# Adjacency rows gathered onto their own node's lane after the column stream, in a graph layer on eight cores

## The chip, the cores and the metric

The kernel runs on one Trainium2 chip, on all eight of its NeuronCores (two dies, cores 0 to 3 and 4 to 7). Each core has TensorE (PE), VectorE (DVE), ScalarE (ACT), GpSimd (POOL) and SyncE (SP), 16 DMA engines, and an on-chip memory of 128 lanes (partitions). The metric is the device time of the slowest core in microseconds.

## The reference

A graph layer over 4096 nodes with 256 features each. `adj` is a 4096 x 4096 matrix of zeros and ones; nodes with a low number have many edges.

```python
A = adj + jnp.eye(N, dtype=adj.dtype)
deg = A.sum(axis=1)
dinv = jnp.where(deg > 0, jax.lax.rsqrt(deg), 0.0)
A = A * dinv[:, None] * dinv[None, :]
R = x[:SIZE_U] @ weightr          # here x is relu(layernorm(x)), SIZE_U = 2048
D = x[SIZE_U:] @ weightd
h = jnp.concatenate([R, D], axis=0)
out = leaky_relu(A @ h + bias, 0.01)
# result: x + out
```

Each core makes the output rows of 512 nodes, its own. What another node adds to them is its normalized features times its edges to the own nodes, weighed by one over the root of its degree, and that degree is the sum of its whole row of `adj`. A node without an edge to an own node adds nothing, and its row need not be read.

## The kernel before, in words

The own nodes are 4 tiles of 128, the other 3,584 nodes are 28 tiles (`OTHERS`). The host only cuts and lays out the inputs.

1. **Column stream.** SP issues the columns of `adj` that belong to the own nodes, transposed: 32 tiles of 128 nodes x 512, 8.4 MB, in five chunks of 4, 4, 8, 8 and 8 tiles (`CHUNKS`), and behind them the own features, the weights and the bias. PE adds the columns up (`column_sums`, for the own degrees), DVE and ACT find the largest entry of each node's columns (`most`): if it is zero, the node isn't needed.
2. **The list.** From `most` the kernel makes a packed list of the needed nodes. `ranks` counts them along a lane, PE adds the counts over the lanes (`offsets`), `places` and `lanes` turn the rank of a node into a fetch number and a lane, `place_codes` and `make_list` (bf16 matmuls with zeros and ones) bring the node's number to that place, and `take_list` writes it to `fetch`. It is done twice: for the first `K1` = 5 fetches from the first 8 tiles, while the stream still runs, and then for the rest.
3. **The gather.** `fetch_rows` on POOL issues two indirect DMAs for each packed tile of 128 listed nodes: the head (features and 2,816 entries of the row, 12,288 bytes a node) and the rest (1,280 entries and the node's 512 column entries, 7,168 bytes). The row's entries are wanted for the degree, the column entries as the second operand of the matmul, since the packed order is not that of the stream. There are 16 sure tiles (`SURE`) and up to 12 extra ones, which run if `ends_int` says so (`extra`, at `EXTRA_AT`), and then as few of their lanes as 16, 32, 64 or 128 hold. The ring has `RING` = 3 slots and one more for extra tiles; tile d is issued when PE has added tile d - 3 (`tile_added`).
4. **One tile.** DVE (`scale_tile`) takes mean and variance, subtracts and clips (`relu`), sums part of the row, waits for ACT's part and roots (`sum_rows`), refines the root (`newton`) and scales: `g`. PE (`add_tile`, `add_half`) adds `g` times the columns to `z_ps`. The first and the second half of the nodes have different weight matrices; packed tiles from 5 to 8 (`MIXED` = 9) may hold both and are then added twice.
5. **The end.** The last sure tile (`LAST` = 15) does not go through `z_ps`: PE turns its relu, weighs it, DVE scales it, and four matmuls add it straight to the output blocks (`add_last`). `z_ps`, scaled by the own nodes' root degrees, is weighed into the same blocks (`weigh_first`, `weigh_second`). ACT copies each block, DVE applies the slope, POOL or DVE adds x, SP stores.

Every engine works its own instructions strictly in the order of the code; the `between` functions place the own nodes' work among the tiles.

Of the kernel before, what the change touches and what calls it, by code (L numbers as in the profile page):

```python
# [10 lines left out]
I32 = mybir.dt.int32  # L26
BF16 = mybir.dt.bfloat16
# [8 lines left out]
LOG_P = 7  # L36
# [4 lines left out]
OTHERS = TILES - OWN_TILES  # L41
OWN_HALF = OWN_TILES // 2
FIRST_HALF = OTHERS // 2
PARTS = [(0, 8), (8, FIRST_HALF), (FIRST_HALF, OTHERS)]
HEAD_COLS = 2816
HEAD = C + HEAD_COLS
REST = N - HEAD_COLS + OWN
ROW = HEAD + REST
CHUNKS = [(0, 4), (4, 8), (8, 16), (16, 24), (24, 32)]
EARLY_CHUNKS = 2  # L50
ACT_CHUNK = 3
K1 = 5
SURE = 16
EXTRA_ROWS = (16, 32, 64, P)
MIXED = 9

EARLY_END = 10
SUMMED = (18, 26)

SUMMED_AT = 1 + (TILES - SUMMED[1]) // 2  # L60
STIRS = 8
OWN_AT = SUMMED_AT + 1
LAST = SURE - 1
EXTRA_AT = SURE - 4
# [8 lines left out]

def build_program():
    nc = bacc.Bacc("TRN2", target_bir_lowering=False, num_devices=CORES)

    table_head = nc.dram_tensor("table_head", [OTHERS * P, HEAD], F32, kind="ExternalInput").ap()
    table_rest = nc.dram_tensor("table_rest", [OTHERS * P, REST], F32, kind="ExternalInput").ap()
    adjT_parts = [nc.dram_tensor(f"adjT{k}", [P, t1 - t0, OWN], F32, kind="ExternalInput").ap()
                  for k, (t0, t1) in enumerate(CHUNKS)]  # L80
# [5 lines left out]
    with ExitStack() as ctx:  # L86
# [10 lines left out]
        slots = sb("slots", [P, RING + 1, ROW])  # L97
        xs = sb("xs", [P, OWN_TILES, C])
        g_own = sb("g_own", [P, OWN_TILES, C])
        relu = sb("relu", [P, 3, C])  # L100
        g = sb("g", [P, 3, 2, C])
        relu_turned = sb("relu_turned", [P, KC, P])
        w_sb = sb("w_sb", [P, 2, KC, C])
        bias_sb = sb("bias_sb", [1, C])
        z_sb = sb("z_sb", [P, 2, KC, OWN])
        y_sb = sb("y_sb", [P, OWN_TILES, C])
        ident = sb("ident", [P, P])
        ones = sb("ones", [P, P])
        zeros = sb("zeros", [P, OWN], BF16)
        before = sb("before", [P, P])  # L110
        iota_p = sb("iota_p", [P, P])
        code = sb("code", [P, 2, OTHERS])
# [3 lines left out]
        need = sb("need", [P, OTHERS])  # L116
        rank = sb("rank", [P, OTHERS])
        place = sb("place", [P, OTHERS])
        place_int = sb("place_int", [P, OTHERS], I32)
        lane_int = sb("lane_int", [P, 2, OTHERS], I32)  # L120
        lane = sb("lane", [P, 2, OTHERS])
        at_lane = sb("at_lane", [P, OTHERS, P], BF16)
        at_fetch = sb("at_fetch", [P, 2, OTHERS, OTHERS], BF16)
        fetch = sb("fetch", [P, OTHERS], U32)
        listed = sb("listed", [P, OTHERS])
        in_half = sb("in_half", [P, OTHERS, 2])
        ends = sb("ends", [P, 2])
# [20 lines left out]
        last_columns = sb("last_columns", [P, OWN])  # L148
# [5 lines left out]
        places_ps, early_ps, late_ps = list_ps[:, 0:6], list_ps[:, 64:64 + K1], list_ps[:, 128:128 + OTHERS - K1]  # L154
        colsum_ps = deg_ps[0:1, :]
        turned_ps, last_ps = deg_ps[:, 0:KC * P], list_ps[:, 0:C]

        adjT_in = [sem(f"adjT_in{k}") for k in range(len(CHUNKS))]
        x_in = sem("x_in")
        consts_in = sem("consts_in")  # L160
        head_in = [sem(f"head_in{s}") for s in range(RING + 1)]
        rest_in = [sem(f"rest_in{s}") for s in range(RING + 1)]
        pool_step = sem("pool_step")
        consts_ready = sem("consts_ready")
        slots_cleared = sem("slots_cleared")
        ranked = sem("ranked")
        offsets_made = sem("offsets_made")
        lanes_ready = sem("lanes_ready")
        list_made = sem("list_made")
        fetch_ready = sem("fetch_ready")  # L170
        ends_ready = sem("ends_ready")
        act_looked = sem("act_looked")
        loop_added = sem("loop_added")
# [3 lines left out]
        head_summed = [sem("head_summed"), sem("extra_head_summed")]  # L177
        rest_summed = [sem("rest_summed"), sem("extra_rest_summed")]
        var_rooted = [sem("var_rooted"), sem("extra_var_rooted")]
        var_ready = [sem("var_ready"), sem("extra_var_ready")]  # L180
        inverse_ready = [sem("inverse_ready"), sem("extra_inverse_ready")]
        rooted = [sem("rooted"), sem("extra_rooted")]
# [3 lines left out]
        g_ready = [sem("g_ready"), sem("extra_g_ready")]  # L186
        g_first_ready = [sem("g_first_ready"), sem("extra_g_first_ready")]
        tile_added = [sem("tile_added"), sem("extra_tile_added")]
        last_relu_ready = sem("last_relu_ready")
        relu_turn_made = sem("relu_turn_made")  # L190
        relu_turned_ready = sem("relu_turned_ready")
        last_weighed = sem("last_weighed")
        z_made = [sem(f"z_made{half}") for half in range(2)]
# [3 lines left out]
        z_copied = sem("z_copied")  # L197
        z_ready = [sem(f"z_ready{half}") for half in range(2)]
        last_columns_ready = sem("last_columns_ready")
# [6 lines left out]
        dve_step = [sem("dve_step"), sem("extra_dve_step")]  # L206
        act_step = sem("act_step")

        def order(d):

            return (0, d) if d < SURE else (1, d - SURE)

        def slot_of(d):
            return d % RING if d < SURE else RING

        def arrived(d):

            return 16 * (d // RING + 1) if d < SURE else 16 * (d - SURE + 1)

        def act_cols(d, k):  # L220
            return LAST_ACT_COLS[k] if d == LAST else ACT_COLS[k]

        def g_of(d):
            return d % 2 if d < SURE else 2

        def slot(d):

            s = slots[:, slot_of(d), :]
            return s[:, 0:C], (s[:, C:HEAD], s[:, HEAD:ROW - OWN]), s[:, ROW - OWN:ROW]

        def fetched_tiles(eng, tile, after=None):


            ends_here = (None, None)

            def extra(d):
                if d < OTHERS:
                    with eng.If(ends_here[1] > d * P):
                        tile(d, ends_here)
                        extra(d + 1)  # L240

            for d in range(SURE):
                if d == K1:
                    eng.wait_ge(ends_ready, 1)
                    ends_here = tuple(eng.value_load(ends_int[0:1, k:k + 1], min_val=0, max_val=N) for k in range(2))
                if d == EXTRA_AT:
                    extra(SURE)
# [157 lines left out]
        def _(dve):  # L405
# [190 lines left out]
            def between(d, ends_here):  # L596
# [7 lines left out]
                if d == 3:  # L604
                    norm_own()
# [268 lines left out]
```

## Time and profile before

| | |
|---|---|
| median of 3 runs | 179.3 us (179.15 to 179.59) |
| span of the profiled execution, slowest core (3) | 174.3 us |
| spans of the eight cores | 163.9 to 174.3 us |
| around the span (median less span) | 5.0 us |
| moved by DMA on core 3 | 50.04 MB |
| busy on core 3 | PE 67%, DVE 69%, ACT 41%, POOL 28% |

The profile page gives no time for the profiled execution but its span, so "around the span" sets the span against the median of the three runs. A share of busy time is a mean over the whole span; the 40 slices of the page, of 4.36 us each, show where it lies.

### The profile page before, as it was taken

How to read it: one execution, taken by the hardware profiler on the slowest of the kernel's cores; microseconds unless marked ns; L12 is line 12 of the kernel's file. 1: busy time of each engine (PE TensorE's matmuls, PEld its weight loads, DVE VectorE, ACT ScalarE, POOL GpSimd, SP SyncE). 2: the span in 40 equal slices, each digit the busy share in tenths (PEclk: the TensorE clock that was granted, in tenths of full speed). 3: DMA queues.
4: the chain of work that ended last, by engine and by line, in shares of the span. 5: the costliest groups of instructions: out<-in, count | busy, mean ns of one | idle time of the engine just before them, and what ended most of it. 6: DMA issues, size and time to landing. Idle time of an engine off the chain costs nothing.

```text
span 174.3 us, 1450 instructions; the slowest of 8 cores (163.9 to 174.3 us)
## 1 busy us (share of the span) xinstructions
PE 116.1 (67%) x310; PEld 42.8 (25%) x310; DVE 119.7 (69%) x414; ACT 71.1 (41%) x131; POOL 49.6 (28%) x53
## 2 busy tenths in 40 slices
PE   0498499239944897647618099399569915794990
PEld 0012111032113221022202044044124502131870
DVE  5851780068999999967679987756697069964844
ACT  6600009140254472535345275362766027616330
POOL 8950085000004044403040404714404000405212
PEclk9999659966999579987555559969969996569697
DMA  5999999999998949999999999999999993077003
GB/s 192 274 302 335 323 335 324 334 343 325 339 319 292 393 142 400 307 287 363 339 324 360 323 361 313 353 352 341 290 374 324 348 311 148 0 245 326 4 2 120
DMA packets 6129, 50.04 MB, mean 287 GB/s; under 512 B 729, under 2 KB 986, under 8 KB 3422
## 3 DMA queue, kind: packets, MB, share of 16 engines
q0 software_dynamic: 4672, 39.93, 67.2%
q1 hardware_dynamic: 1442, 9.96, 17.5%
q8 instruction: 4, 0.07, 0.2%
q14 instruction: 11, 0.09, 0.2%
HBM read 49.60 MB, written 0.52 MB: 288 GB/s over the span
## 4 chain that ended last, share of the span: by engine, by line
DMA 40%; DVE 30%; PE 13%; issue 12%; SPq 1%; POOL 1%; ACT 0%; POOLq 0%; DVEq 0%
DMA adjT<-adjT 18%; DMA slots<-table_rest,fetch 17%; PE z_ps L678 7%; DMA slots<-table_head,fetch 5%; DVE slots L551 2%; DVE g L529 2%; DVE relu L545 2%; DVE stats L539 2%; DVE at_lane L456 2%; DVE rstd_half L564 2%; DVE c_half L568 2%; PE z_ps L767 1%; DVE slots L556 1%; DVE most L417 1%; PE y_ps L767 1%
## 5 line engine op out<-in xcount | busy, mean ns | idle before, releaser
L678 PE MATMUL z_ps<-slots,g 128*128 128x512 f32 x64 | 46.9, 878 | 33.3 <-DVE g L529 30.1
L369 ACT ACTIVATE slots<-slots 128x704 f32<-128x704 f32 (+2 forms) x34 | 48.6, 1430 | 28.7 <-DMA slots<-table_head,fetch 25.7
L303 POOL DMA_INDIRECT slots<-table_head,fetch x17 | 16.9, 997 | 103.4 <-PE z_ps L678 91.8
L655 PE MATMUL deg_ps<-adjT,ones 128*1 128x512 f32 x64 | 36.2, 724 | 6.6 <-DMA adjT<-adjT 6.6
L678 PEld LDWEIGHTS z_ps<-slots,g 128*128 128x128 f32 x64 | 15.3, 260 | 60.2 <-DVE g L529 40.1
L351 ACT ACTIVATE z_root<-z_inv 128x1 f32<-128x1 f32 (+1 forms) x35 | 6.9, 199 | 40.4 <-DVE z_inv L542 22.0
L417 DVE TENSOR_REDUCE most<-adjT 128x4 f32<-128x2048 f32 (+1 forms) x4 | 11.3, 2819 | 11.7 <-DMA adjT<-adjT 11.7
L539 DVE BATCH_NORM_STATS2 stats<-slots 128x6 f32<-128x256 f32 x17 | 7.2, 422 | 16.6 <-DMA slots<-table_head,fetch 9.7
L306 POOL DMA_INDIRECT slots<-table_rest,fetch x17 | 16.9, 997 | 4.6 <-issue 4.6
L556 DVE TENSOR_SCALAR_CACHE_REDUCE slots<-slots,sum_head 128x576 f32<-128x576 f32 x17 | 13.8, 812 | 3.0 <-DMA slots<-table_rest,fetch 2.5
L655 PEld LDWEIGHTS deg_ps<-adjT,ones 128*1 128x1 f32 x64 | 5.6, 94 | 34.4 <-issue 34.4
L362 ACT ACTIVATE seen<-adjT 128x512 f32<-128x512 f32 x8 | 4.9, 614 | 19.0 <-DMA adjT<-adjT 19.0
L551 DVE TENSOR_SCALAR_CACHE_REDUCE slots<-slots 128x512 f32<-128x512 f32 (+1 forms) x17 | 12.3, 726 | 0.0
L529 DVE TENSOR_SCALAR g<-relu,c_half,z_fix 128x256 f32<-128x256 f32 x21 | 8.6, 428 | 0.6
L298 POOL MEMSET slots<- 128x4864 f32 x2 | 8.2, 4141 | 0.0
L678 PE MATMUL z_ps<-adjT,g_own 128*128 128x512 f32 x16 | 7.5, 592 | 0.0
L369 ACT ACTIVATION_READ_ACCUMULATOR slots<-slots 128x1 f32 x34 | 6.3, 187 | 0.0
L545 DVE TENSOR_SCALAR relu<-slots,meanvar 128x256 f32<-128x256 f32 x17 | 6.1, 360 | 0.0
L672 PE MATMUL list_ps<-at_fetch,at_lane 128*128 128x23 bf16 (+1 forms) x72 | 2.6, 173 | 5.0 <-DVE at_fetch L467 3.6
L663 PE MATMUL list_ps<-rank,before 128*128 128x1 f32 x6 | 1.5, 325 | 6.0 <-DVE rank L425 6.0
L564 DVE TENSOR_SCALAR rstd_half<-in_half,z_root,kept 128x2 f32<-128x2 f32 x17 | 5.1, 298 | 0.6
L614 DVE MEMSET slots<- 128x4864 f32 x1 | 4.1, 4112 | 1.9 <-issue 1.9
(108 smaller groups left out, 129.8 us busy)
## 6 DMA issues: line engine op xcount, KB each, us to landing
adjT<-adjT SPq DMA_DIRECT2D x3, 2048.0 KB, 23.3
adjT<-adjT SPq DMA_DIRECT2D x2, 1024.0 KB, 7.5
xs<-x_own SPq DMA_DIRECT2D x1, 512.0 KB, 11.2
w_sb<-weights SPq DMA_DIRECT2D x1, 512.0 KB
slots<-table_head,fetch POOLq DMA_INDIRECT x17, 10.4
slots<-table_rest,fetch POOLq DMA_INDIRECT x17, 11.9
out<-y_sb SPq DMA_DIRECT2D x2, 128.0 KB, 1.8
out<-y_sb SPq DMA_DIRECT2D x1, 256.0 KB, 2.1
```

Source lines behind the costliest of these rows:

```text
L303: nc.gpsimd.indirect_dma_start(out=slots[0:rows, slot_of(d), 0:HEAD], out_offset=None, in_=table_head[:, :], in_offset=at, bounds_check=OT ...
L306: nc.gpsimd.indirect_dma_start(out=slots[0:rows, slot_of(d), HEAD:ROW], out_offset=None, in_=table_rest[:, :], in_offset=at, bounds_check= ...
L369: nc.scalar.activation(columns, columns, ACT.Copy, accum_out=sum_act[:, d, k:k + 1]).then_inc(summed, 1)
L417: return nc.vector.tensor_reduce(most[:, t0:t1], adjT[:, t0:t1, :], AX_X, ALU.max, apply_absolute_value=True)
L529: return nc.vector.tensor_scalar(g[:, g_of(d), half, :], relu[:, g_of(d), :], c_half[:, d, half:half + 1], z_fix[:, d, 1:2], ALU.mult, ALU ...
L539: step(nc.vector.bn_stats(stats[:, d, :], x_rows), extra)
L545: ins = nc.vector.tensor_scalar(relu[:, g_of(d), :], x_rows, meanvar[:, d, 0:1], 0.0, ALU.subtract, ALU.max)
L551: step(nc.vector.tensor_scalar(head, head, 0.0, 1.0, ALU.add, ALU.add, accum_out=sum_dve[:, d, 0:1]), extra)
L556: step(nc.vector.tensor_scalar(rest, rest, 0.0, sum_head[:, one], ALU.add, ALU.add, accum_out=sum_dve[:, d, 1:2]), extra)
L564: nc.vector.tensor_scalar(rstd_half[:, d, :], in_half[:, d, :], z_root[:, d, 1:2], kept[:, one], ALU.mult, ALU.mult)
L655: ins = pe.matmul(colsum_ps, ones[:, 0:1], adjT[:, t, :], start=(t == 0), stop=(t == TILES - 1))
L678: ins = pe.matmul(z_ps[:, half, k, :], g_rows[:, k * P:(k + 1) * P], columns, start=first, stop=False)
```

## The change

The list, its ranks, offsets and placing matmuls are gone. Each needed node's row is gathered onto the lane that the node has in the column stream, so the lanes of nodes that aren't needed are left out of the transfer (their index is past the table's end) and keep what lies in the slot. There are now always 28 tiles of gathered rows, none of them an extra one. The matmul reads the columns from the streamed `adjT`, and the gathered row is features and the full row of `adj` alone, 17,408 bytes, in one indirect DMA. The gather is opened when the last chunk of the column stream has landed. The ring has 6 slots, and a slot is free when DVE and ACT have read it (`dve_taken`, `act_summed`), not when PE has added it. The tail tiles (`DIRECT`) are the two with the densest nodes, 26 and 27; both take the direct way past `z_ps`, and the last is fetched in three parts. Degrees, roots and scales are worked in pairs of tiles, one pair behind (up to pair 9), and ACT does the scaling of `g`. Own features and own columns come first in the stream, and their normalization lies under it.

The host deals the nodes of each half to the lanes with a function of the lane:

```python
def engine_of(partition):
    return 8 * (partition // 64) + (partition // 4) % 8
```

```diff
-RING = 3
+DIRECT = (OTHERS - 2, OTHERS - 1)
+CHUNK = 4
+OPEN_AT = OTHER_CHUNKS - 1
+RING = 6
+BUFS = 8
+LAGGING = 9
+ACT_COLS = 2176
+LAST_PARTS = [(0, 2048), (2048, 3328), (3328, 4096)]
...
+            pool.wait_ge(columns_in[OPEN_AT], 16)
+            for t in range(OTHERS):
+                pool.wait_ge(fetch_ready, t + 1)
+                if t < RING:
+                    pool.wait_ge(slot_cleared[t], 1)
+                else:
+                    pool.wait_ge(dve_taken, t - RING + 1)
+                    pool.wait_ge(act_summed, t - RING + 1)
+                at = bass.IndirectOffsetOnAxis(ap=fetch[:, t:t + 1], axis=0)
+                if t < LAST:
+                    nc.gpsimd.indirect_dma_start(
+                        out=slots[:, t % RING, :], out_offset=None, in_=table[:, :], in_offset=at,
+                        bounds_check=LAST * P - 1, oob_is_err=False).then_inc(got[t % RING], 16)
...
+            def find_needed(k):
+                s = slice(k * CHUNK, (k + 1) * CHUNK)
+                dve.wait_ge(columns_in[k], 16)
+                step(nc.vector.tensor_reduce(most[:, s], adjT[:, s, :], AX_X, ALU.max, apply_absolute_value=True))
+                step(nc.vector.scalar_tensor_tensor(out=picked[:, s], in0=most[:, s], scalar=0.0, in1=code[:, s],
+                                                    op0=ALU.is_gt, op1=ALU.mult))
+                nc.vector.tensor_scalar(fetch[:, s], picked[:, s], float(NONE), None,
+                                        ALU.add).then_inc(fetch_ready, CHUNK)
+            def sum_columns(t, a, b, at):
+                half = (b - a) // 2
+                left, right = columns(t, a, a + half), columns(t, a + half, b)
+                return mark(nc.vector.scalar_tensor_tensor(out=left, in0=left, scalar=0.0, in1=right, op0=ALU.add,
+                                                           op1=ALU.add, accum_out=sum_dve[:, at:at + 1]))
...
+            take_tile(DIRECT[0])
+            take_z(1)
+            take_degrees(DIRECT[0], DIRECT[0] + 1)
+            take_last()
+            scale_direct(0)
+            add_last_sums(1)
+            add_last_sums(2)
+            invert_degrees(slice(LAST, LAST + 1))
+            scale_direct(1)
...
+            turn_direct(0)
+            weigh_direct(0)
+            weigh_second()
+            add_direct(0)
+            turn_direct(1)
+            weigh_direct(1)
+            add_direct(1)
```

Three places in the order of instructions. The first is POOL from the clearing of the slots on; `table_head` and `table_rest` are the two indirect DMAs of a packed tile. Before, these are the first five fetches and the read of the list's end:

```order
L298 MEMSET slots 128x4864 x2
L303 DMA slots<-table_head,fetch 128x3072
L306 DMA slots<-table_rest,fetch 128x1792
L303 DMA slots<-table_head,fetch 128x3072
L306 DMA slots<-table_rest,fetch 128x1792
L303 DMA slots<-table_head,fetch 128x3072
L306 DMA slots<-table_rest,fetch 128x1792
L303 DMA slots<-table_head,fetch 128x3072
L306 DMA slots<-table_rest,fetch 128x1792
```

In the changed kernel POOL does, from the same place to its end:

```order
L219 MEMSET slots 128x4352 x3
L231 DMA slots<-table,fetch 128x4352 x27
L236 DMA slots<-last,fetch 128x2304
L236 DMA slots<-last,fetch 128x1280
L236 DMA slots<-last,fetch 128x768
L243 TENSOR_TENSOR adjT<-adjT,dinv_row 128x512 x2
L248 TENSOR_TENSOR own_rows<-own_rows,xs 128x256 x2
```

Thirty indirect DMAs stand in a row, the own factors are multiplied into the direct tiles' columns behind them, and the scaling of `z_sb` has left POOL.

The second place is DVE in one tile. Before, one packed tile (ahead of these rows stands the `BN_STATS`, behind them the scaling of `g`):

```order
L540 BN_AGGR meanvar<-stats 128x2
L541 TENSOR_SCALAR z_in<-meanvar 128x1
L542 RECIPROCAL z_inv<-z_in 128x1
L545 TENSOR_SCALAR relu<-slots,meanvar 128x256
L551 TENSOR_SCALAR slots,sum_dve<-slots 128x512
L553 TENSOR_TENSOR sum_head<-sum_dve,sum_act 128x1
L556 TENSOR_SCALAR slots,sum_dve<-slots,sum_head 128x576
L559 TENSOR_SCALAR z_in<-sum_dve,sum_act 128x1
L561 RECIPROCAL z_inv<-z_in 128x1
L562 TENSOR_SCALAR kept<-z_in 128x1
L564 TENSOR_SCALAR rstd_half<-in_half,z_root,kept 128x2
L481 TENSOR_TENSOR z_fix<-z_root 128x2
```

In the changed kernel, the degree work of one pair (L384 to L377), the next tile's rows, and the scales of the pair (L391 to L394):

```order
L384 SCALAR_TENSOR_TENSOR degree<-sum_dve,sum_act 128x2
L374 SCALAR_TENSOR_TENSOR product<-degree,spread 128x2
L376 RECIPROCAL inverse<-product 128x2
L377 SCALAR_TENSOR_TENSOR inverse<-degree,inverse 128x2
L363 BN_STATS stats<-slots 128x6
L349 SCALAR_TENSOR_TENSOR slots,sum_dve<-slots 128x960
L366 BN_AGGR meanvar<-stats 128x2
L355 TENSOR_SCALAR g<-slots,meanvar 128x256
L359 TENSOR_SCALAR spread<-meanvar 128x1
L391 TENSOR_TENSOR square<-root 128x2
L392 SCALAR_TENSOR_TENSOR square<-square,product 128x2
L394 SCALAR_TENSOR_TENSOR c<-square,root 128x2
```

A tile has five instructions of its own, and seven small ones serve two tiles; the wait for ACT's root lies behind another tile's work.

The third place is PE at the end. Before, from the last matmuls into `z_ps` on (`z_ps` also holds two of the output blocks, and the branches that don't run on this core stand between these rows and the last two):

```order
L711 MATMUL z_ps<-slots,g 128x512 x2
L734 MATMUL deg_ps<-ident,relu 128x128 x2
L737 COMPARE_AND_BRANCH
L767 MATMUL y_ps<-w_sb,z_sb 128x256 x2
L767 MATMUL z_ps<-w_sb,z_sb 128x256 x2
L737 UNCONDITIONAL_BRANCH
L742 MATMUL list_ps<-w_sb,relu_turned 128x256 x2
L744 COMPARE_AND_BRANCH
L767 MATMUL y_ps<-w_sb,z_sb 128x256 x2
L767 MATMUL z_ps<-w_sb,z_sb 128x256 x2
```

In the changed kernel, from the last 14 matmuls into `z_ps` (seven tiles) on:

```order
L550 MATMUL z_ps<-adjT,g 128x512 x14
L598 MATMUL deg_ps<-ident,g 128x128 x2
L605 MATMUL list_ps<-w_sb,relu_turned 128x256 x2
L576 MATMUL y_ps<-w_sb,z_sb 128x256 x2
L576 MATMUL z_ps<-w_sb,z_sb 128x256 x2
L576 MATMUL y_ps<-w_sb,z_sb 128x256 x2
L576 MATMUL z_ps<-w_sb,z_sb 128x256 x2
L614 MATMUL y_ps<-g,adjT 128x256 x2
L614 MATMUL z_ps<-g,adjT 128x256 x2
L598 MATMUL deg_ps<-ident,g 128x128 x2
L605 MATMUL list_ps<-w_sb,relu_turned 128x256 x2
L614 MATMUL y_ps<-g,adjT 128x256 x2
```

The weighing of `z_sb` stands behind the first direct tile's turn and weighing, and the last tile's turn stands behind the adding of the one before it.

## Rows read from the trace of the kernel before

**Rows 1.** The page: engine shares, and clock, DMA and GB/s by slice.

```profile
PE 116.1 (67%) x310; PEld 42.8 (25%) x310; DVE 119.7 (69%) x414; ACT 71.1 (41%) x131; POOL 49.6 (28%) x53
...
PEclk9999659966999579987555559969969996569697
DMA  5999999999998949999999999999999993077003
GB/s 192 274 302 335 323 335 324 334 343 325 339 319 292 393 142 400 307 287 363 339 324 360 323 361 313 353 352 341 290 374 324 348 311 148 0 245 326 4 2 120
```

**Rows 2.** DMA queues (packets, MB, share of 16 engines) and one issue line.

```profile
q0 software_dynamic: 4672, 39.93, 67.2%
q1 hardware_dynamic: 1442, 9.96, 17.5%
...
slots<-table_head,fetch POOLq DMA_INDIRECT x17, 10.4
```

**Rows 3.** Busy time by stretch: engines, granted clock, DMA share, GB/s.

```profile
30.50:134.60 104.10, 70.07 (x189) 24.80 (x187) 80.13 (x312) 47.52 (x85) 25.65 (x26) 0.79 0.96 329
...
148.00:174.30 26.30, 17.71 (x50) 9.84 (x49) 16.38 (x55) 9.18 (x20) 7.66 (x7) 0.76 0.32 116
```

**Rows 4.** The same view, one stretch of the steady gather.

```profile
75.00:100.00 25.00, 12.71 (x22) 4.47 (x22) 18.97 (x82) 10.81 (x21) 5.93 (x6) 0.60 0.99 336
```

**Rows 5.** Span and mean granted clock of two cores.

```profile
core 3: 174.3 us, clock 0.808
...
core 5: 163.9 us, clock 0.844
```

**Rows 6.** POOL in order of time: start, us, what, idle before it.

```profile
21.72 1.18 POOL L303 DMA_INDIRECT slots<-table_head,fetch  x1 [10.75 <-issue]
...
150.45 0.99 POOL L303 DMA_INDIRECT slots<-table_head,fetch  x1 [15.88 <-PE z_ps L678]
```

**Rows 7.** DVE and ACT groups by form: busy us, mean ns of one.

```profile
L369 ACT ACTIVATE slots<-slots 128x2304 f32<-128x2304 f32 x16 | 33.9, 2119 | 25.6 <-DMA slots<-table_head,fetch 25.5
...
L551 DVE TENSOR_SCALAR_CACHE_REDUCE slots<-slots 128x512 f32<-128x512 f32 x16 | 10.9, 679 | 0.0
...
L539 DVE BATCH_NORM_STATS2 stats<-slots 128x6 f32<-128x256 f32 x17 | 7.2, 422 | 16.6 <-DMA slots<-table_head,fetch 9.7 <-issue 6.8
...
L545 DVE TENSOR_SCALAR relu<-slots,meanvar 128x256 f32<-128x256 f32 x17 | 6.1, 360 | 0.0
...
L561 DVE RECIPROCAL z_inv<-z_in 128x1 f32<-128x1 f32 x17 | 2.8, 164 | 0.6
...
L644 DVE SCALAR_TENSOR_TENSOR y_sb<-y_sb 128x256 f32<-128x256 f32 x4 | 2.1, 530 | 1.9 <-ACT y_sb L402 1.9
...
L551 DVE TENSOR_SCALAR_CACHE_REDUCE slots<-slots 128x1280 f32<-128x1280 f32 x1 | 1.5, 1474 | 0.0
```

**Rows 8.** PE in order of time, matmuls of 512 columns (x4 is two).

```profile
6.58 9.65 PE L655 MATMUL deg_ps<-adjT,ones 128*1 128x512 f32 x16 [6.58 <-DMA adjT<-adjT]
...
106.65 1.88 PE L678 MATMUL z_ps<-slots,g 128*128 128x512 f32 x4
...
145.88 3.78 PE L678 MATMUL z_ps<-slots,g 128*128 128x512 f32 x4 [5.89 <-DVE g L529]
```

**Rows 9.** All engines in order of time at the end.

```profile
161.05 0.71 PE L734 MATMUL deg_ps<-ident,relu 128*128 128x128 f32 x4 [2.61 <-DVE relu L545]
...
161.80 0.37 ACT L378 COPY relu_turned<-deg_ps 128x256 f32<-128x256 f32 x1 [0.86 <-PE deg_ps L734]
...
164.52 1.52 PE L742 MATMUL list_ps<-w_sb,relu_turned 128*128 128x256 f32 x4
...
165.88 1.03 PE L767 MATMUL y_ps<-w_sb,z_sb 128*128 128x256 f32 x4
166.18 0.54 DVE L581 TENSOR_SCALAR g<-list_ps,c_half,z_fix 128x256 f32<-128x256 f32 x1 [0.99 <-PE list_ps L742]
...
167.60 1.03 PE L757 MATMUL y_ps<-g,last_columns 128*128 128x256 f32 x4
```

More of the change, by code:

```diff
@@ L35 @@
 P = 128
-LOG_P = 7
 KC = C // P
@@ L205, in build_program, with x_rows, columns, arrived @@
         out_done = sem("out_done")
[L206 to L247, printed above, removed]
-                tile(d, ends_here)
-                if after:
-                    after(d, ends_here)
-            return ends_here
-        def y_sum(b):
+        def x_rows(t):
+            return slots[:, t % RING, 0:C]
+        def columns(t, a, b):
+            return slots[:, t % RING, C + a:C + b]
+        def arrived(t):
+            return 16 * (t // RING + 1)
+        def y_block(b):
             return y_ps[:, b, 0:C] if b < 2 else z_ps[:, 0, b - 2, 0:C]
+        turned_block = deg_ps[:, 0:C]
+        weighed_block = list_ps[:, 0:C]
         block = ctx.enter_context(nc.Block())
@@ L383, in between @@
-            def between(d, ends_here):
-                if d == SUMMED_AT:
+            nc.scalar.activation(warm[:], ones[:, 0:1], ACT.Sqrt).then_inc(act_step, 1)
+            for s in (0, 1, 2):
+                nc.scalar.activation(slots[:, s, :], ones[:, 0:1].broadcast_to([P, ROW]), ACT.Copy,
+                                     scale=0.0).then_inc(slot_cleared[s], 1)
+            def sum_columns(t, a, b, at):
+                cols = columns(t, a, b)
+                nc.scalar.activation(cols, cols, ACT.Copy, accum_out=sum_act[:, at:at + 1]).then_inc(act_summed, 1)
@@ L493, in scale_own @@
[L493 to L505 removed]
+            steps = [0]
@@ L651, in _, with column_sums @@
         def _(pe):
[L652 removed]
+            def column_sums(t0, t1, first, last):
                 for t in range(t0, t1):
[L655 to L665 removed]
@@ L667, in make_list @@
-            def make_list(part, t1, d0, d1, made):
-                pe.wait_ge(lanes_ready, part + 1)
-                for t in range(t1):
-                    for k in range(2):
-                        ins = pe.matmul(made, at_lane[:, t, :], at_fetch[:, k, t, d0:d1], start=(t == 0 and k == 0),
-                                        stop=(t == t1 - 1 and k == 1))
-                ins.then_inc(list_made, 1)
-            def add_nodes(half, g_rows, columns, first):
-                for k in range(KC):
-                    ins = pe.matmul(z_ps[:, half, k, :], g_rows[:, k * P:(k + 1) * P], columns, start=first,
-                                    stop=False)
-                return ins
@@ L865 @@
         }
-        for k, (t0, t1) in enumerate(CHUNKS):
-            in_map[f"adjT{k}"] = np.ascontiguousarray(adjT[t0:t1].transpose(1, 0, 2))
+        for n, (a, b) in enumerate(LAST_PARTS):
+            part = adj[last, a:b]
+            in_map[f"last{n}"] = np.concatenate([x[last], part], axis=1) if n == 0 else np.ascontiguousarray(part)
+        for k in range(OTHER_CHUNKS):
+            in_map[f"columns{k}"] = np.ascontiguousarray(adjT[:, k * CHUNK:(k + 1) * CHUNK])
         in_maps.append(in_map)
```

859 lines of the change are left out of this document (360 added, 499 removed).

## The prediction, on record before the changed kernel ran

> **What bounds the kernel now.** I read the slices of the page first. The DMA line stands at 9 from the second slice to the 33rd, but for a dip in slices 13 to 15, while PE and DVE vary; behind slice 33 it falls to 0 and comes back for three slices [rows 1]. So two regimes: the 16 DMA engines bind to about 148 us, and something else the last 26 us. The stretches say it in numbers: 329 GB/s at a share of 0.96 from 30.5 to 134.6, 336 at 0.99 in its steady part, and 116 at 0.32 from 148 on [rows 3, 4]. Then POOL: the last sure tile is issued at 150.45, after 15.88 us of waiting for PE to add the tile three before it [rows 6]. The DMA engines thus ran dry because the ring of three hangs on the slow path through DVE and PE, while core 3 works an extra tile. Core 5, without one, is 10.4 us shorter [rows 5]. Last the queues: 39.93 MB of rows gathered, 9.96 MB by SP [rows 2].
>
> 39.93 MB by 19,456 bytes a node are 2,052 nodes. Counted from the reference's inputs (seed 0), core 3 needs just 2,052 of its 3,584 others, the eight cores 1,976 to 2,052. So lanes without a node moved nothing: the extra tile fetched 16 lanes for 4 nodes.
>
> **The sum.** *Column stream, 30 us.* x, own columns and the other chunks are 8.91 MB. The first seven slices moved (192 + 274 + 302 + 335 + 323 + 335 + 324) x 4.36 us = 9.09 MB [rows 1], so the last chunk lands near 30. Nothing else shares the stream now.
>
> *Opening, +1.9.* POOL then issues a tile in 1.0 to 1.2 us [rows 6]; I allow 1.9 to the first row, of which weights and bias (0.52 MB, 1.6 us) fill most. Bounds 0.5 and 3. Before, the first fetch started at 21.7, inside the stream; that overlap only set the order of the same bytes, so its loss costs the gap alone.
>
> *Gather, +106.3.* 2,052 x 17,408 bytes = 35.7 MB instead of 39.9, at 336 GB/s [rows 4]. Mean end 138.2.
>
> The Trainium skill ("HBM Reference", Specifications) gives about 358 GB/s to a core whose neighbour streams too; by it the gather would be 99.8 us and the sum 6.5 us less. The row of this kernel is lower, and the sum goes by the row.
>
> *Uneven engines, +7.* Packed tiles gave each of 16 engines eight lanes of work. Now gaps stand where they fall. With the kernel's own `engine_of` the rows of core 3 are 113 to 142 by engine, mean 128; core 2 has one of 142, core 1 one of 138. At 336 / 16 = 21 GB/s a row takes 0.829 us; the 142 rows would take 117.7 us if nothing relieved that engine (+11.4), and 106.3 if the ring evened all (+0). Relief comes as others finish: one slice moved 400 GB/s [rows 1], 25 an engine, 0.696 us a row. Working core 3 down (all 16 to 113 rows, then the rest share 336 until 25 each is reached) gives 114.5, +8.2. The ring of six holds the fast engines back a little earlier; I take 7. Last row at 145.2.
>
> The Trainium skill ("DMA: Bandwidth & Descriptors", The descriptor swizzle) states the same fixed map from lane to engine that the kernel's function has. No row here names an engine. By the page the unevenness is real.
>
> *Do the engines keep up?* DVE per tile, from [rows 7]: statistics 0.42; the sum of 960 pairs, not in the trace, between 1.0 (slope of the two plain sums, (1474 - 679) / 768 = 1.04 ns a column) and 2.0 (the 530 ns of 256 columns with its fixed part, x 3.75): I take 1.2, near the plain sum, since 530 is mostly fixed; 0.36 for the clip, and two small ones of 0.16 with their gaps, 0.4. That is 2.4. Seven small ones per pair with their gaps add 0.8: 3.2 us. A sparse tile (52 to 66 rows, the first 14) comes each 14th of 62 x 0.829 = 3.7 us on its slowest engine, 3.0 on the mean; a dense one (76 to 88) each 4.2. Own work (some 4.4 us) lags DVE by one to two tiles, and six slots hold it; cost 0, bounds 0 and 4. ACT: 2.1 for the sum (2,304 columns took 2.12), 0.4 to scale 256 columns (its copy of 256 took 0.37 [rows 9]) and some 0.2 for read and root, 2.7 in all: hidden. POOL: 30 issues of 1.2, hidden. PE: 16 column-sum records took 9.65 us, others of 512 columns 1.88 for four [rows 8]; the 64 are thus 30 to 39 us, I take 32, from 9 us on (PE now waits for DVE's norm of the own rows, a dozen instructions, ahead of the self loops), done near 41, before the third tile is in. At 39 they end at 48, and ACT, which must copy the degrees behind tile 2, stands 6 us; the ring holds that. A tile's two matmuls take 1.88 at 2.4 GHz and 3.78 at 1.2 GHz [rows 8]; the latter only just passes the sparse pace of 3.0 to 3.7, the six tiles of slack and the steady work cover it. Doubling from 34 to 52 accumulations thus costs nothing; if it stayed at 1.2 GHz all through, the first half would lag by some 4 us more.
>
> *Tail, +15.7.* The serial work starts with tile 25, the last that goes through `z_ps`. From its landing: DVE takes it 2.4, degree work 0.9, ACT root 0.2, scales 0.6, ACT scales two 0.8, gaps 0.3: 5.2. PE adds tiles 24 and 25, eight records, 3.4 at 2.4 GHz: 8.6. Then in PE's order: turn 0.7, ACT copy 0.4, weigh 1.5, `weigh_second` 4 x 0.86 = 3.4 (two groups start 0.86 apart), first direct add 1.7, second turn 0.7, copy 0.4, weigh 1.5, scaling 0.5: 19.4 [rows 9]. From the last direct matmuls' start to the span's end it was 174.3 - 167.6 = 6.7. Together 26.1 us behind tile 25. Tiles 26 and 27 have 112 and 121 rows, 15 on the slow engine, at 0.696: 10.4 us. So 15.7 behind the last row (14.0 if the engines were even, since the two tiles then take 12.1; 20 if PE is at 1.2 GHz). The last tile's own path (last sum, degree, root, scale, some 2.6 + 6.7) is shorter and hidden.
>
> Sum: 30 + 1.9 + 106.3 + 7 + 15.7 = 160.9 of span against 174.3, and with the same 5.0 around it **166 us** against 179.3. Gained: 4.2 MB less, 12.5 us, and the dry tail of 26 us becomes 16; given back: the uneven engines.
>
> **Rivals.**
> 1. *The engines even out* (ring and relief do more than I think): unevenness 0 to 2 and tail 14: 30 + 1.9 + 107.3 + 14 + 5 = 158. For it: DMA shares of 0.99 in the steady part. Against: a ring of six is about the lead that 142 to 113 rows make, so it binds late.
> 2. *DVE becomes the bound.* If the paired sum costs 2.0, a tile is 4.0: 26 tiles from 35 us plus 5.8 of own work end at 145, against tile 25's landing near 135; span 145 - 2.4 + 26.1 = 169, time 174. For it: DVE is at 69% already and gets 28 tiles for 17. Against: a tile goes from 15 DVE instructions to 8.5.
> 3. *Slower*: the same mechanism further on. To reach 180 tile 25 must be through DVE at 151, 4.24 us a tile; that is, 1.0 more than my price for each, from the paired sum (2.2, above its upper bound) or from waits: DVE waits within a pair for ACT's sum and root, and ACT stands in order behind `deg_row` and the pair before. For the last three pairs that round trip is not covered. From 1.0 us of such waits per tile the change loses.
> 4. *The gaps cost after all*: if an unneeded lane took as long as a row, 3,584 rows would be 186 us of gather, span over 230. Against: the bytes of the trace are those of the needed nodes to the last, with 12 such lanes in the extra tile.
>
> **How the numbers follow.** Forecast (161 to 171) 0.66; rival 1 (155 to 161) 0.17; rival 2 and mishaps of the clock (171 to 178.8) 0.11; slower by over 0.3%, rivals 3 and 4, 0.05; no change 0.01. 0.3% is what a measurement of this kernel can tell from none, 0.5 us. The time given is the likeliest case's, 166. The range has to leave out two in ten at most: 157 takes in most of rival 1 (all engines even is 156 with the opening at its lower bound), 173 the unrelieved engine (+4.4) with 3 us of DVE or clock. The likeliest case's own range is 161 to 171. Faster 0.94, same 0.01, slower 0.05.
>
> **What would show it.** The stream ends near 30 us and the software queue holds some 35.7 MB; the slices of DMA stay at 9 from the second to past 130 us, then fall off over 5 to 10 us rather than at once: that is the unevenness. If they fall at once near 138, rival 1. POOL's fetches should wait mostly for DVE, seldom long. DVE per tile 3.2 with idle time for DMA ahead of most statistics; if that idle time is gone, rival 2. The chain should be DMA, then the PE chain behind tile 25. I would be wrong if the DMA share sinks under 0.9 in the middle, which means the ring binds, or if tile 25 to the end is far from 26 us.

## The result, and the profile after

The changed kernel took 172.56 us, median of four runs (170.41 to 173.85), against 179.44 for the kernel before beside it; the ratio is 0.955, with a 95% interval of 0.946 to 0.965. Two later sets gave 170.2 against 178.0 (0.955, 0.942 to 0.969) and 171.16 against 177.69 (0.965, 0.959 to 0.971). Two of the first four executions, the profiled one (173.85) among them, ran in the chip's slower state, which takes a per cent or two longer; the ratios set the fast ones (here 170.41 and 172.13) against fast ones. It is faster by 3.5 to 4.5%. The forecast was 166 in a range from 157 to 173: the direction and the range hold, and the size of the gain was given as nearly twice what it is.

The page of the changed kernel, of core 2: the span, the shares of the engines, the slices and the DMA queues, read as in [rows 1, 2]:

```profile
span 172.1 us, 1192 instructions; the slowest of 8 cores (165.8 to 172.1 us)
...
PE 111.7 (65%) x266; PEld 44.9 (26%) x266; DVE 112.8 (66%) x346; ACT 87.2 (51%) x115; POOL 49.0 (28%) x46
...
PEclk9999999999955559999999669956999999969998
DMA  6999999579999999969999999999999996300003
GB/s 179 240 282 330 297 358 341 168 223 306 312 296 328 308 332 332 312 239 297 297 300 322 340 344 324 352 328 352 328 348 332 335 316 238 126 23 0 0 0 122
...
q0 software_dynamic: 4256, 35.57, 62.6%
q1 hardware_dynamic: 1874, 9.96, 18.7%
```

35.57 MB in place of 39.93: 2,043 rows of 17,408 bytes, core 2's needed ones to the last. The DMA line has a new hole where the stream meets the gather (slices 8 and 9, 168 and 223 GB/s), and its end is longer: 9, 6, 3, 0 where it was 9, 3, 0. In between one slice, the 18th, falls to 6 (239 GB/s). The 26 dry microseconds of before [rows 3] are gone; there are still some 17 after the last row.

The same in stretches of my choice (columns as in [rows 3]), around the opening, in the gather and at the end:

```profile
31.00:33.00 2.00, 2.00 (x6) 0.34 (x4) 0.99 (x4) 0.00 (x0) 0.00 (x0) 1.00 0.65 236
33.00:34.00 1.00, 1.00 (x4) 0.25 (x3) 1.00 (x1) 0.00 (x0) 0.56 (x1) 1.00 0.04 16
34.00:35.30 1.30, 1.30 (x5) 0.25 (x3) 1.15 (x3) 0.00 (x0) 0.99 (x2) 1.00 0.01 0
35.30:37.00 1.70, 1.70 (x6) 0.34 (x4) 0.00 (x0) 0.00 (x0) 1.40 (x2) 1.00 0.99 256
...
35.30:50.00 14.70, 9.93 (x24) 1.76 (x21) 4.51 (x14) 4.72 (x5) 6.57 (x7) 0.92 0.99 300
50.00:75.00 25.00, 11.99 (x26) 5.80 (x26) 18.27 (x75) 16.77 (x24) 4.96 (x5) 0.70 0.97 320
75.00:100.00 25.00, 16.23 (x34) 6.67 (x35) 17.14 (x67) 16.21 (x24) 10.62 (x8) 0.91 0.94 300
100.00:125.00 25.00, 15.57 (x29) 6.17 (x28) 16.93 (x61) 15.71 (x22) 5.95 (x6) 0.82 1.00 336
...
141.00:146.00 5.00, 5.00 (x13) 2.19 (x12) 3.11 (x8) 3.21 (x3) 0.00 (x0) 1.00 0.67 254
146.00:150.00 4.00, 1.71 (x5) 0.57 (x4) 2.03 (x12) 2.12 (x5) 0.00 (x0) 1.00 0.31 131
150.00:154.00 4.00, 4.00 (x6) 1.52 (x5) 2.12 (x7) 2.11 (x2) 0.00 (x0) 0.57 0.09 35
```

For 2.3 us (33.0 to 35.3) the DMA engines move next to nothing. The gather then runs at 300 GB/s at first and reaches the 336 of [rows 4] only from 100 us on. From 141 on ever fewer of the 16 engines work: 0.67, 0.31 and 0.09 of them, and 0.09 is little more than one. The completion semaphore of a tile, to which each engine adds one, tells the same: for tile 25 the first engine was done at 128.3, the median one at 134.3, the last at 144.9; for the last piece of the last tile 141.2, 145.9 and 154.6.

POOL and DVE in order of time, at the place where [rows 6] had the long wait of a ring of three, and under the stream:

```profile
33.44 1.18 POOL L231 DMA_INDIRECT slots<-table,fetch  x1 [20.60 <-DMA adjT<-columns]
...
75.06 1.88 POOL L231 DMA_INDIRECT slots<-table,fetch  x1 [4.75 <-DVE spread L359]
...
122.88 0.99 POOL L231 DMA_INDIRECT slots<-table,fetch  x1 [2.57 <-ACT slots L260]
```

```profile
6.79 6.08 DVE L454 TENSOR_SCALAR own_in<-meanvar 128x4 f32<-128x4 f32 x1
6.86 6.91 DVE L456 TENSOR_SCALAR own_rows<-xs,meanvar 128x256 f32<-128x256 f32 x4
...
13.81 0.90 DVE L444 TENSOR_TENSOR adjT<-adjT,ident 128x128 f32<-128x128 f32 x4
...
14.86 21.36 PE L541 MATMUL deg_ps<-adjT,ones 128*1 128x512 f32 x43 [14.86 <-DVE adjT L444]
```

The second fence shows something the prediction had not: an instruction on 4 columns takes 6.08 us and ends with POOL's clearing of its slots (1.8 to 12.8 us), and PE starts 6 us later than I had it.

The groups by form that answer to the prices from [rows 7]:

```profile
L260 ACT ACTIVATE slots<-slots 128x2176 f32<-128x2176 f32 x27 | 54.4, 2015 | 63.4 <-DMA slots<-table,fetch 63.4
L349 DVE SCALAR_TENSOR_TENSOR slots<-slots 128x960 f32<-128x960 f32 x27 | 33.4, 1237 | 0.0
...
L281 ACT ACTIVATE g<-g,c 128x256 f32<-128x256 f32 x26 | 11.7, 495 | 3.9 <-DVE c L394 3.9
L363 DVE BATCH_NORM_STATS2 stats<-slots 128x6 f32<-128x256 f32 x27 | 11.5, 426 | 35.6 <-DMA slots<-table,fetch 35.6
```

The end, in order of time:

```profile
144.90 2.02 ACT L260 ACTIVATE slots<-slots 128x2176 f32<-128x2176 f32 x1 [1.63 <-DMA slots<-table,fetch]
...
149.21 5.40 PE L550 MATMUL z_ps<-adjT,g 128*128 128x512 f32 x8 [2.29 <-ACT g L281]
...
155.51 1.13 PE L605 MATMUL list_ps<-w_sb,relu_turned 128*128 128x256 f32 x4 [0.46 <-ACT relu_turned L286]
...
161.66 0.61 PE L598 MATMUL deg_ps<-ident,g 128*128 128x128 f32 x4
...
162.30 0.37 ACT L286 COPY relu_turned<-deg_ps 128x256 f32<-128x256 f32 x1 [4.94 <-PE deg_ps L598]
...
162.57 0.42 ACT L260 ACTIVATE slots<-slots 128x256 f32<-128x256 f32 x1
...
163.12 0.22 DVE L436 SCALAR_TENSOR_TENSOR degree<-sum_dve,degree,sum_act 128x1 f32<-128x1 f32 x1 [3.29 <-ACT slots L260]
...
165.41 1.10 PE L614 MATMUL y_ps<-g,adjT 128*128 128x256 f32 x4 [1.55 <-DVE g L407]
```

From tile 25's landing (144.90) to the end of the span, 172.1, it is 27.2 us, one after the other in the order that the prediction gave. PE had waited only 2.3 us for tile 25 (ahead of 149.21). In the two other profiles of the changed kernel the slowest core had no such wait, as the first run below shows. The last row is in at 154.6, but ACT sums it only at 162.57, behind the copy that PE's first direct add (159.9 to 161.8) had kept waiting.

### The profile page after: what moved, and what is told of

Its sections match the earlier page's. It is cut to its first block, busy times and chain, and to the rows that moved or that the text cites. A ratio compares the mean times of both kernels' runs of the same rounds, so it can differ in the third digit from the quotient of the medians.

```text
span 172.1 us, 1192 instructions; the slowest of 8 cores (165.8 to 172.1 us)
## 1 busy us (share of the span) xinstructions
PE 111.7 (65%) x266; PEld 44.9 (26%) x266; DVE 112.8 (66%) x346; ACT 87.2 (51%) x115; POOL 49.0 (28%) x46
## 3 DMA queue, kind: packets, MB, share of 16 engines
q0 software_dynamic: 4256, 35.57, 62.6%
HBM read 71.83 MB, written 0.52 MB: 421 GB/s over the span
## 4 chain that ended last, share of the span: by engine, by line
DMA 63%; DVE 12%; PE 8%; ACT 7%; issue 6%; SPq 3%; POOL 1%; POOLq 0%
DMA slots<-table,fetch 47%; DMA adjT<-columns 16%; ACT slots L260 5%; PE z_ps L550 3%; SPq L195 2%; DVE slots L349 2%; DVE g L355 1%; DVE stats L363 1%; DVE own_rows L531 1%; POOL slots L231 1%; PE y_ps L576 1%; PE z_ps L576 1%; PE y_ps L614 1%; ACT g L281 1%; DVE own_rows L535 1%
## 5 line engine op out<-in xcount | busy, mean ns | idle before, releaser
L260 ACT ACTIVATE slots<-slots 128x2176 f32<-128x2176 f32 (+3 forms) x30 | 56.7, 1889 | 63.4 <-DMA slots<-table,fetch 63.4
L550 PE MATMUL z_ps<-adjT,g 128*128 128x512 f32 x104 | 55.2, 678 | 31.4 <-ACT g L281 31.4
L231 POOL DMA_INDIRECT slots<-table,fetch x27 | 29.7, 1098 | 81.4 <-ACT slots L260 45.0
L550 PEld LDWEIGHTS z_ps<-adjT,g 128*128 128x128 f32 x104 | 21.6, 218 | 63.3 <-ACT g L281 39.8
L349 DVE SCALAR_TENSOR_TENSOR slots<-slots 128x960 f32<-128x960 f32 (+3 forms) x30 | 35.0, 1165 | 0.0
L340 DVE TENSOR_REDUCE most<-adjT 128x4 f32<-128x2048 f32 x7 | 16.0, 2282 | 1.7 <-DMA adjT<-columns 1.7
L281 ACT ACTIVATE g<-g,c 128x256 f32<-128x256 f32 x26 | 11.7, 495 | 3.9 <-DVE c L394 3.9
L255 ACT ACTIVATE slots<-ones 128x4352 f32<-128x4352 f32 x3 | 11.2, 3811 | 0.0
L219 POOL MEMSET slots<- 128x4352 f32 x3 | 11.0, 3715 | 0.0
L355 DVE TENSOR_SCALAR g<-slots,meanvar 128x256 f32<-128x256 f32 x28 | 9.9, 353 | 1.0
```

What stands on the lines that cost most here:

```text
L219: nc.gpsimd.memset(slots[:, s, :], 0.0).then_inc(slot_cleared[s], 1)
L231: nc.gpsimd.indirect_dma_start(out=slots[:, t % RING, :], out_offset=None, in_=table[:, :], in_offset=at, bounds_check=LAST * P - 1, oob_i ...
L255: nc.scalar.activation(slots[:, s, :], ones[:, 0:1].broadcast_to([P, ROW]), ACT.Copy, scale=0.0).then_inc(slot_cleared[s], 1)
L260: nc.scalar.activation(cols, cols, ACT.Copy, accum_out=sum_act[:, at:at + 1]).then_inc(act_summed, 1)
L281: nc.scalar.activation(g[:, t % BUFS, :], g[:, t % BUFS, :], ACT.Copy, scale=c[:, t:t + 1]).then_inc(g_ready, 1)
L340: step(nc.vector.tensor_reduce(most[:, s], adjT[:, s, :], AX_X, ALU.max, apply_absolute_value=True))
```

## The experiments

Theory 1: the gather is bound by the DMA engines, each lane always served by one of them, so that the engine with the most rows sets when the last tiles are complete; other engines' work hardly counts. Theory 2: DVE, ACT and POOL's ring hold the gather back. Each run is set against the kernel before; the changed kernel itself stood at 0.955, 0.955 and 0.965 in the three sets that held it. The set of the ring, the opening, the clearing and the tail didn't, so differences there are taken from the ratios.

### The changed kernel beside the others

No edit. It was run with the first and with the last set.

> The changed kernel as it is, so that the others have it timed beside them. Its time before was 170.4 to 173.9 us. Both theories: 170 to 173 us; tile 25's row lands on its last engine some 10 us after the median engine.

> The changed kernel once more, beside the three others: 0.955 of the kernel before, 169.5 to 172 us.

Measured: 170.2 us, 0.9551 (0.942 to 0.969), and 171.16 us, 0.965 (0.959 to 0.971). In the profile of the first of these sets (an execution of 171.07 us), on its slowest core (0, 2,026 rows), tile 25 was in at 128.6 on the median engine and at 139.1 on the last. ACT in order of time there, and behind the dots the chain of waits, in PE from then on:

```profile
118.43 2.02 ACT L260 ACTIVATE slots<-slots 128x2176 f32<-128x2176 f32 x1 [4.09 <-DMA slots<-table,fetch]
...
120.45 0.89 ACT L281 ACTIVATE g<-g,c 128x256 f32<-128x256 f32 x2
...
120.99 6.65 PE z_ps L550 x8
...
139.53 12.02 PE z_ps L550 x28
```

At 118.4 tile 20 is complete. ACT sums it, and only behind that sum scales tiles 16 and 17, as its order of code has it. From there PE works without a wait for 30.6 us: tiles 16 to 18 with two own tiles among them, the first weighing, and seven tiles (19 to 25) that had queued, up to 151.55. So the end hangs on tile 20, and tile 25, complete at 139.1, isn't waited for.

### Rows dealt evenly to the engines

```diff
-out=picked[:, s], in0=most[:, s], scalar=0.0
+out=picked[:, s], in0=mask[:, s], scalar=0.0     # a fixed input
```

> The rows that are fetched are picked by a fixed pattern instead of by need: 2,043 rows on every core, with core 2's count in every tile, but dealt so that each DMA engine has 127 or 128 in all (its output is that of other rows; every instruction stays, but the test of need isn't used). Theory 1 (the uneven engines set the end): the last engine lands with the median one, so tile 25 is in 8 to 10 us earlier and the time falls to 162 to 165 us, although seven of eight cores fetch as many rows as before or up to 3% more. Theory 2 (DVE, ACT and the ring of six hold the gather back, and the last engine is late by that): bytes and instructions are the same, so 170 to 172 us.

Measured: 164.69 us, 0.924 (0.911 to 0.937), 5.5 us less than the changed kernel beside it. On the same core, 0, tile 25 was in on its last engine at 134.1, 2.1 behind the median one, and 5.0 earlier than in the run beside it; tile 20 was complete at 113.0, 5.4 earlier. That is theory 1; theory 2 had no change. The chain of waits is the same as before the edit, moved by the 5.4 us:

```profile
115.55 6.71 PE z_ps L555 x8
122.26 1.72 PE z_ps L577 x4
...
128.04 1.06 PE y_ps L581 x4
...
134.15 12.02 PE z_ps L555 x28
```

It runs in PE from 115.55 us on (120.99 before the edit). PE's queue is thus next to the DMA engines in both kernels. By this chain what the rows gain up to tile 20 reaches the end on this core, and what they gain behind it doesn't. Core 2, which has the engine with 142 rows, got its whole gather in 110.4 us (34.7 to 145.1) instead of 116.0 (34.5 to 150.5), with the same number of rows in every tile.

### One engine with more rows

```diff
+share = np.full(16, (1 - extra) / 15); share[5] = extra     # extra = 156 / 2043
```

> The same fixed pattern with 2,043 rows, but one DMA engine has 154 of them and the other fifteen 125 or 126. Theory 1: against the even pattern the one engine has 26 rows more at 0.65 to 0.84 us, +12 to +18 us in the landing of tile 25, so 175 to 181 us, more than the changed kernel itself with its 142. Theory 2: as the even pattern, within 2 us.

Measured: 177.77 us, 0.998 (0.989 to 1.008), 13.1 us over the even pattern with the same rows, bytes and instructions; the last piece landed at 160.9 instead of 147.0. One engine with 26 rows more than its 128 takes the whole gain over the kernel before away. Its stretches (core 0) show the engine alone:

```profile
140.00:145.00 5.00, 5.00 (x19) 2.85 (x19) 1.79 (x5) 1.82 (x1) 0.13 (x1) 1.00 0.92 331
145.00:150.00 5.00, 5.00 (x14) 2.35 (x13) 3.35 (x15) 3.39 (x7) 0.00 (x0) 1.00 0.07 28
150.00:160.00 10.00, 8.73 (x24) 4.05 (x23) 7.12 (x26) 6.28 (x9) 0.00 (x0) 1.00 0.07 28
```

A share of 0.07 is one of sixteen, and it moves 28 GB/s. Each of the last whole rows took this engine 0.65 us, where a row took 0.84 in the mean of the run. This also bears on the Trainium skill ("DMA: Bandwidth & Descriptors", The descriptor swizzle), where each engine has fixed lanes. The pattern was dealt by that map, and this trace agrees with it: one engine was late.

### Shorter sums

```diff
-                sum_columns(t, 0, ACT_COLS, t)
+                sum_columns(t, 0, 544, t)
...
-                sum_columns(t, ACT_COLS, N, t)
+                sum_columns(t, N - 480, N, t)
```

> The changed kernel with shorter sums: ACT sums 544 of its 2,176 columns and DVE 480 of its 1,920 in tiles 0 to 26, so the degrees are those of a part of the row. DVE's tile gets 0.75 us shorter and ACT's 1.35. Theory 1: the gather is bound by the DMA engines; at most the ring stalls between 31 and 100 us go, and the tail is 0.5 to 1 us shorter behind tile 25: 168 to 171 us, 1 to 3 less than the changed kernel. Theory 2: 28 tiles less 0.75 to 1.35 each are up to 20 us, of which the sparse half counts: 8 to 12 less, 160 to 164 us.

Measured: 169.97 us, 0.952 (0.940 to 0.965), beside 170.2: no difference. ACT's busy time fell from 87 to 51 us and DVE's from 113 to 91, and the last engine was still 4.4 us behind the median one (148.3 and 143.9, core 1). Tile 25 was complete on that core at 139.3, as in the unedited kernel beside it. Theory 2 falls here, and not only because PE's queue could hide a gain: the gather itself did not move.

### Four slots

```diff
-RING = 6
+RING = 4
```

> Four slots instead of six. Theory 1 with uneven engines: a fast engine may run at most four tiles ahead, so it stands idle while the slow one works; DMA share falls under 0.95 in the middle and the time rises by 4 to 9 us, 174 to 179. If six slots were more than is needed: 170 to 171.

Measured: 171.9 us, 0.966 (0.956 to 0.975), within or barely over the changed kernel's own ratios. My expectation missed. The stretches of its slowest core (4) say why:

```profile
50.00:75.00 25.00, 15.32 (x30) 7.16 (x31) 21.75 (x86) 19.85 (x29) 9.64 (x8) 0.70 0.82 267
146.00:148.00 2.00, 2.00 (x6) 0.87 (x5) 1.56 (x5) 2.00 (x3) 0.00 (x0) 1.00 1.00 415
148.00:151.00 3.00, 3.00 (x8) 1.33 (x7) 0.00 (x0) 0.59 (x2) 0.00 (x0) 1.00 0.29 117
```

The engines do stand idle in the middle (0.82), but at the end all sixteen work up to 148 and the last is 1.2 us behind the median (150.6 and 149.4). The time of the slow engine is spent either way: in the middle the other engines wait for it, or at the end. So six slots are worth little here. That the slowest engine goes on without a pause would explain it; no view shows a single engine over the whole gather.

### The gather opened one chunk earlier

```diff
-OPEN_AT = OTHER_CHUNKS - 1
+OPEN_AT = OTHER_CHUNKS - 2
```

> The gather is opened when the last chunk but one has landed, with all else as in the changed kernel. In its trace the DMA engines stand idle for some 2.8 us between the last column packet (31.6) and the first gathered one (34.4), and DMA binds. Theory 1 (every idle microsecond of the DMA engines is one of the time): 2 to 3 us less, 167.5 to 168.5 where the changed kernel has 170.2. Theory 2 (the last chunk is now late by what the gather takes from it, PE's column sums and ACT's degree row wait, and that is what holds the ring): no gain or up to 2 us lost.

Measured: 166.35 us, 0.931 (0.922 to 0.939), 2.4 to 3.4% under the changed kernel's ratios, 4 to 6 us, where I expected 2 to 3. The hole is gone:

```profile
33.00:34.00 1.00, 1.00 (x4) 0.22 (x3) 0.75 (x1) 0.00 (x0) 0.73 (x2) 1.00 1.06 242
34.00:35.30 1.30, 1.30 (x4) 0.25 (x3) 1.30 (x1) 0.00 (x0) 1.03 (x2) 1.00 0.79 255
```

The hole was 2.3 us. From 31 to 50 us this core (1) moved 311 GB/s, and 249 in the unedited kernel's profile of 171.07 us, which makes 3.5 us at 336 GB/s: the hole and the slow start behind it. What is above that is not taken apart.

### POOL's clearing moved out of DVE's way

```diff
+            pool.wait_ge(loops_added, OWN_TILES)
             for s in (3, 4, 5):
```

> POOL clears its three slots only after DVE has added the self loops, with all else as in the changed kernel, where DVE's steps on the own rows took 6.1 and 1.8 us each while POOL cleared. Expected by both theories in the trace: these steps fall to 0.2 and 0.35 us, PE's column sums start near 9 instead of 14.9 and end near 41 instead of 46, and ACT doesn't wait for them. Theory 1: the time stays within 0.7 us, 169.5 to 170.9. Theory 2 (ACT's stand behind the degree row costs gather time): 2 to 4 us less.

Measured: 170.08 us, 0.954 (0.939 to 0.969). The same two DVE lines, now with the clearing from 9.7 us on:

```profile
6.39 0.17 DVE L455 TENSOR_SCALAR own_in<-meanvar 128x4 f32<-128x4 f32 x1
6.47 1.14 DVE L457 TENSOR_SCALAR own_rows<-xs,meanvar 128x256 f32<-128x256 f32 x4
...
9.74 6.56 PE L542 MATMUL deg_ps<-adjT,ones 128*1 128x512 f32 x11 [9.74 <-DVE adjT L445]
```

6.08 us became 0.17, PE starts 5.1 us earlier, and the time doesn't move, as theory 1 has it.

### Another order at the end

```diff
-            weigh_second()
-            add_direct(0)
-            turn_direct(1)
-            weigh_direct(1)
+            weigh_second(0)
+            turn_direct(1)
+            weigh_second(1)
+            weigh_direct(1)        # into another bank
+            add_direct(0)
             add_direct(1)
```

> PE turns the last tile's relu between the two halves of the second weighing and weighs it, into another bank, ahead of both direct adds; all else as in the changed kernel. In the changed kernel's end, turn, copy and weighing of the last tile (0.5, 0.4, 1.1) and ACT's last sum stand behind the first direct add. If that serial order binds the end: 2 to 2.5 us less, 167.7 to 168.5 beside 170.2. If the last rows do (they land on the slowest engine some 17 us before the end): no change.

Measured: 167.61 us, 0.941 (0.933 to 0.950), 1.4 to 2.4% under the changed kernel, 2.5 to 4 us. The serial order of PE binds the end, not the last rows, as its chain from 121 us on says too.

### Shorter rows

```diff
-    table = nc.dram_tensor("table", [LAST * P, ROW], ...)
+    table = nc.dram_tensor("table", [LAST * P, ROW - OWN], ...)
```

> The changed kernel with the last 512 of 4,096 columns left out of every gathered row but the last tile's, 15,360 bytes instead of 17,408 (the degrees lack those columns). This is in reverse what the change did to the row's length. Some 1,920 rows of 2,048 bytes are 3.9 MB, at 336 GB/s 11.7 us. Theory 1 (DMA bytes bind): 10 to 12.5 us less than the changed kernel, 158 to 160 where it has 170. If rows cost by their number more than by their bytes: under 8 us less.

Measured: 160.67 us, 0.906 (0.900 to 0.912), 10.5 us less than the changed kernel beside it at 171.16. The 2,048 bytes that the change took off a row are thus worth about 10.5 us, if a cut from 17,408 bytes is worth what the cut from 19,456 was. A row's packet took 0.74 us in the mean instead of 0.84, so rows cost by their bytes. It is more than the 6.5 to 8 us by which the changed kernel is faster: by this estimate all the rest of the change together costs some 3 us.

### Together

Opened one chunk earlier, cleared later and the new order; and opened three chunks earlier (`OPEN_AT = OTHER_CHUNKS - 4`) with the new order.

> Opened one chunk earlier, POOL's clearing later, and the new order of the tail, together. One earlier gave 0.9305 of the kernel before against 0.9551, the tail's order 0.9414, later clearing 0.9542. If the first two are independent: 0.9305 - 0.0137 = 0.917, some 164 us. If the tail is then held by the last rows: 0.925.

> The new order of the tail, and the gather opened when four of seven chunks have landed. The idle gap is gone either way; the bytes are the same. Theory 1: as opened one chunk earlier with the tail's order, 0.917 of the kernel before. Rival: the last chunks and with them the own degrees come 10 us later, ACT stands behind them at the degree row and the ring stalls: 1 to 4 us more.

Measured: 162.78 us, 0.918 (0.912 to 0.924), the independent sum; and 161.83 us, 0.912 (0.905 to 0.919). The rival of the second, that late column chunks hold ACT and the ring, doesn't show: the DMA share from 31 to 50 us is 1.00, at 334 GB/s. Neither the hole nor the slow start of the gather is left. It is the fastest kernel of this study that computes everything, 9 us under the changed kernel and 16 under the kernel before.

## Why the prediction was right in direction and short in size

- **What bounds.** Right in part: the DMA engines, then PE's order. Shorter sums, later clearing and fewer slots leave the time where it was, or within its interval. But the border lies earlier than I had it: PE's order holds the end from tile 20 on, not from tile 25.
- **Bytes.** Right in mechanism: 35.57 MB, every lane that isn't needed left out. Priced at 12.5 us for the 4.2 MB; the run with 3.9 MB less gave 10.5, of 11.7 expected.
- **Stream and opening: mis-sized, +3.4.** I had the first row at 31.9. The last engine finished the last chunk at 32.5, and the first gathered packet came at 35.3. I had weights and bias fill the gap; they were issued right behind the chunk and were nearly over at 33, while POOL's first issue only started at 33.44. The first seven slices moved 8.7 MB, not 9.1.
- **Gather: mis-sized, +6.0 in the profiled execution.** Mean and unevenness were 113.3 us together; from 35.3 to 154.6 it took 119.3. The term that failed is the rate, 336 GB/s from the first row on: it was 300, 320 and 300 up to 100 us, and 336 only from there. That lacks some 5.4 us. Why it starts slower is open. With even rows core 2 took 110.4 us, 4.1 over my 106.3: 304 GB/s in its first 15 us are 1.5 of it, and its engines still ended 4.3 apart. The 142 rows on one engine cost it 5.6 more, against my 7, so unevenness was sized about right. So was the relief. On the last engine tiles 26 and 27, some 14 rows, took from 144.9 to 154.6, about my 0.696 a row. That the whole came near the 117.7 of an engine without relief is chance.
- **The share in the middle.** I would be wrong if it sank under 0.9. It did so in one slice (the 18th), where POOL's issue at 75.06 had waited 4.75 us for DVE, and was 0.97 and 0.94 over the stretches. In the profile of 171.07 us core 2 had 0.94 and 0.96 there, and with even rows 1.00 and 1.01. ACT's and DVE's in-order waits hold POOL up for 2 to 5 us at most fetches; the queued tiles cover most of that.
- **PE's queue: put at nothing, and this is the step that failed in the mechanism.** I let PE keep up and counted only two tiles ahead of the first turn. Two own tiles and the first weighing stand between tiles 17 and 19, and I had no price for them there; with tiles 16 to 25 they are 30.6 us without a wait. On the slowest core of the 171.07 us run this ends at 151.55, though tile 25 was in at 139.1. With even rows tile 25 came at 134.1, where I had it, and the span ended 29.6 us behind it, not 26.1.
- **Tail: right on the profiled core.** 26.1 from tile 25 on was forecast, 27.2 measured there; the eight records into `z_ps` took 5.4 instead of 3.4, since the clock stood at its lower level for part of them (0.57 between 150 and 154). Behind the last row it was 17.5 instead of 15.7. That core is one of those where tile 25 came late enough to be waited for.
- **The paired sum.** 1.2 us taken, between bounds of 1.0 and 2.0; 1.24 measured. ACT's sum 2.02 of 2.1. Rival 2 and the first half of rival 3 rested on this price and fell with it.
- **Around the span: wrong, -3.25.** I put 5.0 us around the span, from a profiled execution of 174.3 and a median of other runs. In the runs in which both are known the difference is 1.7 to 1.9, for either kernel (173.85 and 172.1 here; 179.52 and 177.8 in a run of the kernel before). By that the profiled execution of before took some 176.1, less than the median.

The span of the profiled execution came out 3.4 + 6.0 + 1.8 = 11.2 us over the sum's 160.9, and the error around it took 3.25 back: 166 + 8 = 174 is what that execution took (173.85), and the median of its four runs is 1.3 below that. So the time lies inside the range with nearly a third of the miss hidden by another one. That is luck.

## What to carry to other kernels

Packing work onto all lanes costs bookkeeping, but it also makes the DMA engines' shares equal. When rows stay on fixed lanes with gaps, count the rows of each engine and price the gather by the fullest one; here it came to 0.82 us a row of 17,408 bytes with 142 rows (116.0 us) and 0.81 with 154 (125.2). Dealing by expected density evens the mean and not the draw. Then lay out the whole queue of the engine that takes the tiles, with all that stands among them: if it has a backlog, the tile that starts the backlog sets the end, not the last one. And let the next transfer's issue overlap the end of the one before: a wait for "landed" ahead of an issue leaves the queues empty for that issue's whole latency.

## What was not expected of the hardware

- A DVE instruction on 4 columns took 6.08 us while POOL was clearing memory, and 0.17 us when it wasn't. It began at 6.79, under the second of three clearings, and ended with the third at 12.9. In the run with the later clearing a reduction of 2,048 columns took 2.29 beside it, no longer than alone, and a conversion of 4 columns 1.84 instead of 0.17.
- A lane left out of a gather still leaves a packet of 4 bytes and 9 ns in the trace. On core 2 there are 2,027 packets of 4 bytes; its 30 gathers have 480 completions and 1,553 such lanes (1,541 nodes, the 6 of the last tile in three parts), and 6 of these lanes lie in packets of 3,076 bytes.
- The line of the page on memory read says 71.83 MB for the changed kernel, on core 2 as on core 0, where the packets of core 2 read 45.1 (45.6 moved, 0.5 of them stores). The difference, 26.7 MB, is nearly the 26.8 of 1,541 rows: it counts what was asked for and not what moved, and taken alone it would speak for the fourth rival.
